# A hybrid of convolution gates, attentions and experts on one core: the choice, counts and last heads at the end of the softmax attentions, and the roots and output bias of the linear attention

## The diff under test

In `attend`, the last image's heads are inverted, normalised and turned right behind their transpose rather than one step to a slot; one more image (four rather than three) has its rows normalised on ScalarE; the choice works on logits that are not multiplied by the row's root, so that it waits for no root and has 12 steps rather than 13, and the root multiplies the difference of the two top logits afterwards; the two counting products, and the small constants they need, move from `expert_sums` to the end of `attend`. In `attend_linear`, one power of 4 values replaces two of 2; the output's bias and its share in the second gate are two more products of one row each into the accumulation of the output projection, where GpSimd added the bias to the tokens and VectorE added the gate's share. In `spatial_gate`, the sums and projections of the gate weights move from the loop over the images to the chain of small steps ahead of it, and three copies of the result from VectorE to ScalarE.

```diff
@@ spatial_gate, TensorE
+                def turn_rest():
+                    pe.wait_ge(given_taken, 3)
                     nc.tensor.matmul(ps[:, 7, 384:384 + E2], consts["ones"][:], gate2[:], start=True, stop=True)
                     nc.tensor.matmul(ps[:, 7, 384 + E2:384 + E2 + E3], consts["ones"][:], gate3[:], start=True,
-                                     stop=True).then_inc(bias_turned, 1)
-                    nc.tensor.transpose(ps[:, 4, 0:128], given["wo"][2][:, 0:128], consts["ident"][:])
-                    nc.tensor.transpose(ps[:, 4, 128:256], given["o_bias"][:, 1, :], consts["ident"][:])\
-                        .then_inc(bias_turned, 1)
+                                     stop=True).then_inc(gates_summed, 1)
+                    nc.tensor.transpose(ps[:, 5, 0:128], given["wo"][2][:, 0:128], consts["ident"][:])
+                    nc.tensor.transpose(ps[:, 5, 128:256], given["o_bias"][:, 1, :], consts["ident"][:])\
+                        .then_inc(rest_turned, 1)
...
                 nc.tensor.matmul(ps[:, 0, 32:32 + IMAGES], turned[0:C2, 1, :], squeezed[:], start=True,
                                  stop=True).then_inc(small_on_pe, 1)
+                turn_rest()
                 pe.wait_ge(small_on_dve, 2)
...
                                  stop=True).then_inc(small_on_pe, 1)
+                project_gates()
...
-                    if m == 5:
-                        project_gates()
@@ spatial_gate, ScalarE
                 nc.scalar.activation(gate, ps[:, 0, 32:32 + IMAGES], ACT.Sigmoid).then_inc(small_on_act, 1)
+                take_rest()
                 act.wait_ge(small_on_dve, 3)
                 nc.scalar.activation(q_exp[:], ps[0:IMAGES, 3, 0:C2], ACT.Exp, bias=q_one[:, 0:1],
                                      accum_out=q_one[:, 1:2]).then_inc(small_on_act, 1)
...
                     if m == 3:
-                        take_rest()
+                        take_gates()
@@ spatial_gate, VectorE
                                         negate=True).then_inc(small_on_dve, 1)
+                dve.wait_ge(gates_summed, 1)
+                for i, at, gate_weight in ((1, 384, given["gate2"]), (2, 384 + E2, given["gate3"])):
+                    wide = gate_weight.shape[1]
+                    last = nc.vector.scalar_tensor_tensor(
+                        out=given["wv"][i][:, 128:128 + wide], in0=ps[:, 7, at:at + wide], scalar=-1.0 / C,
+                        in1=gate_weight[:], op0=ALU.mult, op1=ALU.add)
+                last.then_inc(gates_centred, 1)
                 dve.wait_ge(small_on_act, 2)
...
-                    if m == 7:
-                        take_gates()
@@ attend
-    LATE = 3
+    LATE = 4
...
+                nc.gpsimd.tensor_tensor(ranks["before"][:], consts["before"][:], consts["ones"][:], ALU.subtract)
+                nc.gpsimd.tensor_copy(ranks["ones"][:], consts["ones"][:]).then_inc(ranks_cast, 1)
+                nc.gpsimd.tensor_copy(ranks["number"][:], consts["tile"][:])
+                nc.gpsimd.memset(ranks["restart"][:], 1.0).then_inc(ranks_cast, 1)
...
+                pe.wait_ge(ranks_cast, 1)
+                pe.wait_ge(choice_stepped, STEPS * len(GROUPS2))
+                pe.wait_ge(max_ready, SLOTS)
+                for bank, of in ((0, "before"), (1, "ones")):
+                    nc.tensor.matmul(ps[:, bank, 0:TILES * E2].rearrange("p (e t) -> p e t", e=E2), ranks[of][:],
+                                     choice[1][:].rearrange("p t e -> p e t"), start=True, stop=True)
...
                     for g, tiles in enumerate(GROUPS2):
-                        last = tiles.stop == TILES
-                        i = s - 4 * (IMAGES + tiles.stop // 2 - 1 + (5 if last else 6))
+                        i = s - 4 * (IMAGES + tiles.stop // 2 - 1 + 5)
                         if 0 <= i < STEPS:
                             if i == 0:
                                 dve.wait_ge(logits_ready, tiles.stop // 2)
-                                dve.wait_ge(rstd_ready, IMAGES + tiles.stop // 2)
...
+                def subtract_tops():
+                    dve.wait_ge(choice_stepped, STEPS * len(GROUPS2))
+                    dve.wait_ge(rstd_ready, COUNT)
+                    top = choice[2]
+                    nc.vector.tensor_tensor(gap[:], top[:, 1, :], top[:, 0, :], ALU.subtract)\
+                        .then_inc(choice_stepped, 1)
+                    dve.wait_ge(choice_stepped, STEPS * len(GROUPS2) + 1)
+                    nc.vector.tensor_tensor(gap[:], gap[:], rstd[:, IMAGES:COUNT, :].rearrange("p n a -> p (n a)"),
+                                            ALU.mult)
...
+                    steps = runs(n - 3) and n - 3 < COUNT - 1
                     if j == 0:
                         if runs(n - 3):
                             turn_heads(n - 3)
+                            if n - 3 == COUNT - 1:
+                                invert_sums(n - 3)
+                                normalise(n - 3)
+                                turn_normed(n - 3)
...
                     choose(s)
+                subtract_tops()
@@ attend_linear
+                nc.gpsimd.tensor_copy(out_bias[:, 0:C], o_bias[0:1, :])
+                nc.gpsimd.tensor_copy(out_bias[:, C:], bias_gated[0:1, :]).then_inc(bias_placed, 1)
...
+                def roots(n):
+                    pool.wait_ge(spread_in_ready, n + 1)
+                    nc.gpsimd.tensor_scalar(raised_in[:, n % 2], spread_in[:, n % 2, :, 1], LN_EPS, None, ALU.add)\
+                        .then_inc(eps_in_added, 1)
+                    pool.wait_ge(eps_in_added, n + 1)
+                    nc.gpsimd.tensor_tensor(roots_in[:, n % 4], raised_in[:, n % 2, None, :].to_broadcast([128, 2, 2]),
+                                            power[:], ALU.pow).then_inc(rstd_in_ready, 1)
...
-                def add_bias(n):
-                    pool.wait_ge(in_normed, n + 1)
-                    at = tokens[:, 2 * n:2 * n + 2, :]
-                    nc.gpsimd.tensor_tensor(at, at, o_bias[:, None, :].to_broadcast([128, 2, C]), ALU.add)\
-                        .then_inc(bias_added, 1)
...
                     if not odd and runs(n + 3):
-                        root(n + 3, spread_in, raised_in, rstd_in, spread_in_ready, eps_in_added, rstd_in_ready)
-                        nc.gpsimd.tensor_tensor(std_in[:, (n + 3) % 4], raised_in[:, (n + 3) % 2], power[:, 1],
-                                                ALU.pow).then_inc(std_in_ready, 1)
+                        roots(n + 3)
...
-                    if odd and runs(n + 2):
-                        add_bias(n + 2)
...
                     for a in range(2):
-                        mm = nc.tensor.matmul(out_part(a), normedT[:, a, :], w["o"][:], start=True, stop=True)
+                        nc.tensor.matmul(out_part(a), consts["ones"][0:1, :], out_bias[:], start=True, stop=False)
+                        mm = nc.tensor.matmul(out_part(a), normedT[:, a, :], w["o"][:], start=False, stop=True)
...
-                    dve.wait_ge(std_in_ready, n + 1)
+                    dve.wait_ge(rstd_in_ready, n + 1)
...
-                dve.wait_ge(bias_added, n + 1)
...
-                        link(nc.vector.tensor_tensor(own, own, bias_gated[:, None, :].to_broadcast(few), ALU.add))
@@ expert_sums and ordering
-STEPS = 13
+STEPS = 12
...
     def exponential(act):
-        act.wait_ge(gap_ready, 1)
         if taken == 2:
-            nc.scalar.activation(first[:], first[:], ACT.Exp).then_inc(exp_ready, 1)
+            nc.scalar.activation(first[:], gap[:], ACT.Exp).then_inc(exp_ready, 1)
...
     def order(dve):
-        dve.wait_ge(counted, 1)
...
-                cast_constants(pool)
...
                 turn_weights(range(4))
-                count(pe)
                 turn_weights(range(4, E2))
...
-                choose(dve)
                 order(dve)
```

More of the change, by code:

```diff
@@ L130, in spatial_gate @@
         bias_taken = sem("bias_taken")
+        gates_summed = sem("gates_summed")
+        gates_centred = sem("gates_centred")
+        rest_turned = sem("rest_turned")
         rest_taken = sem("rest_taken")
@@ L286, in take_rest, with take_gates @@
                 def take_rest():
-                    act.wait_ge(bias_turned, 2)
-                    nc.scalar.activation(rest[:].rearrange("p i c -> p (i c)"), ps[:, 4, 0:256],
+                    act.wait_ge(rest_turned, 1)
+                    nc.scalar.activation(rest[:].rearrange("p i c -> p (i c)"), ps[:, 5, 0:256],
                                          ACT.Copy).then_inc(rest_taken, 1)
+                def take_gates():
+                    act.wait_ge(gates_projected, 1)
+                    nc.scalar.activation(given["wo"][1][:, 128:128 + E2], ps[:, 4, 256:256 + E2], ACT.Copy)
+                    nc.scalar.activation(given["wo"][2][:, 128:128 + E3], ps[:, 4, 288:288 + E3], ACT.Copy)
+                    nc.scalar.activation(given["bias_gated"][:], ps[:, 4, 288 + E3:288 + 2 * E3], ACT.Copy)
```

(52 more changed lines are left out.)

28 lines of the change are left out of this document (10 added, 18 removed).

## What the kernel has to compute

```python
x = x + L0_conv(_gn(x))                        # channel and spatial gates
x = L1_conv(x, W_fc, b_fc, W_last, b_last)     # softmax attention, 16 images of 256 tokens, 8 heads
t = _to_tokens(x)                              # 4096 tokens of 128
t = t + L2_attn(_ln_t(t), Wq, Wk, Wv, Wo)      # causal softmax attention, window of 64
t = t + L2_ffn(_ln_t(t), gate_weight, w1, w2)  # 16 experts, top 2, mean of the hidden rows by expert
t = t + L3_attn(_ln_t(t), Wq, Wk, Wv, Wo, bo)  # causal linear attention
t = t + L3_ffn(_ln_t(t), Ws, bs, W1, b1, W2, b2)  # 8 experts, top 1

# in L2_ffn:
gate_logits = x @ gate_weight.T
top_vals, top_idx = jax.lax.top_k(gate_logits, TOP_K)
routing_w = softmax(top_vals)
mask = any(top_idx[:, :, None] == arange(E), axis=1)
counts = sum(mask, axis=0)
h_mean = einsum('tef,te->ef', silu(x @ w1), mask) / maximum(counts, 1)
out = einsum('tk,tkd->td', routing_w, (h_mean @ w2)[top_idx])

# in L3_attn:
q = relu(x @ Wq) + eps; k = relu(x @ Wk) + eps
d_inv = 1.0 / einsum('bhnd,bhnd->bhn', q, cumsum(k))
out = einsum('bhnd,bhnde,bhn->bhne', q, ctx, d_inv) @ Wo + bo
```

## Where the time went without the edit

| | us |
|---|---|
| median of 3 runs | 858.41 (854.4 to 858.81) |
| the profiled execution's own time | 856.38 |
| its span in the trace | 854.6 |
| TensorE busy, of the span | 673.5 (79%) |
| VectorE busy | 619.5 (72%) |
| GpSimd busy | 444.4 (52%) |
| ScalarE busy | 407.6 (48%) |

### One profiled run, no edit

How to read it: one execution, slowest core, us unless ns; L and a number is a source line. 1 busy time by engine, 2 the same in 40 slices (tenths; PEclk the granted TensorE clock), 3 DMA queues, 4 the chain that set the end, 5 groups by cost and what they waited for, 6 DMA issues and landing times. The chain is left out here.

```text
span 854.6 us, 20823 instructions
## 1 busy us (share of the span) xinstructions
PE 673.5 (79%) x6993; PEld 504.0 (59%) x6993; DVE 619.5 (72%) x1737; ACT 407.6 (48%) x790; POOL 444.4 (52%) x600
## 2 busy tenths in 40 slices
PE   1678899999999998987546998765978787259994
PEld 0254566666666665654436888653756565159992
DVE  4754577878877878886697888776477777647764
ACT  1543555656665455442454666511755555034432
POOL 0436012222248887887207777604767887715551
PEclk9879999999999999997657999996998999569995
DMA  7900000000000000001001222505200000122216
GB/s 210 330 31 1 3 3 2 2 3 3 2 4 3 3 22 15 15 16 32 13 0 44 54 54 54 45 1 163 64 2 11 17 14 20 53 64 70 62 47 197
DMA packets 42315, 37.37 MB, mean 44 GB/s; under 512 B 8947, under 2 KB 34536, under 8 KB 42212
## 3 DMA queue, kind: packets, MB, share of 16 engines
q1 hardware_dynamic: 35300, 24.55, 10.0%
q0 software_dynamic: 4800, 9.40, 4.9%
q10 hardware_dynamic: 2112, 2.10, 0.8%
HBM read 26.76 MB, written 9.46 MB: 42 GB/s over the span
## 5 line engine op out<-in xcount | busy, mean ns | idle before, releaser
L934 DVE TENSOR_REDUCE attend_negmax<-ps 128x4 f32<-128x1024 f32 (+1 forms) x128 | 139.5, 1090 | 74.9 <-PE ps L738 74.3
L869 ACT ACTIVATE attend_prob<-ps 128x1024 f32<-128x1024 f32 (+1 forms) x128 | 110.9, 867 | 139.4 <-PE ps L748 139.4
L738 PE MATMUL ps<-attend_key,attend_query 32*128 32x256 f32 (+2 forms) x1024 | 124.8, 360 | 13.2 <-DVE attend_negmax L934 12.1
L748 PE MATMUL ps<-attend_query,attend_key 32*128 32x256 f32 (+2 forms) x1024 | 125.9, 362 | 1.6 <-ACT attend_prob L869 1.6
L738 PEld LDWEIGHTS ps<-attend_key,attend_query 32*128 32x128 f32 x1024 | 79.6, 184 | 53.8 <-issue 46.0
L1907 POOL DMA_INDIRECT sums_xs<-table,sums_source x79 | 76.7, 971 | 56.5 <-DVE sums_source L1839 32.7
L748 PEld LDWEIGHTS ps<-attend_query,attend_key 32*128 32x128 f32 x1024 | 89.0, 186 | 2.9 <-issue 2.8
L1622 PE MATMUL ps<-sums_xT,sums_own 128*128 128x128 f32 x632 | 84.3, 281 | 0.0
L1622 PEld LDWEIGHTS ps<-sums_xT,sums_own 128*128 128x128 f32 x632 | 78.9, 196 | 0.0
L664 POOL TENSOR_SCALAR attend_raised<-attend_spread 128x2 f32<-128x2 f32 x32 | 7.4, 232 | 126.3 <-DVE attend_spread L994 126.3
L2140 POOL DMA_INDIRECT outputs<-expert_y,expert_token x39 | 37.9, 972 | 50.3 <-DVE expert_y L2246 46.4
(11 more groups left out here) (367 smaller groups left out, 1593.5 us busy)
## 6 DMA issues: line engine op xcount, KB each, us to landing
attend_query<-attend_negmaxT SPq DMA_DIRECT2D x512, 0.5 KB
w<-in_L_ffn_w SPq DMA_DIRECT2D x1, 4096.0 KB, 27.9
expert_xs<-slots SPq DMA_DIRECT2D x39, 64.5 KB, 1.9
x<-in_x ACTq DMA_DIRECT2D x4, 512.0 KB, 7.3
table<-rows SPq DMA_DIRECT2D x16, 128.0 KB
experts<-in_L_ffn_W SPq DMA_DIRECT2D x1, 2048.0 KB, 9.0
experts<-in_L_ffn_W SPq DMA_DIRECT2D x4, 512.0 KB, 10.0
rows<-outputs SPq DMA_DIRECT2D x8, 256.0 KB, 5.2
```

Source lines behind the costliest of these rows:

```text
L738: return nc.tensor.matmul(ps[:, SCORE + i, at:at + width], query[rows, n % 3, odd, a * 128:(a + 1) * 128], key[rows, n % 3, odd, from_:fro ...
L748: return nc.tensor.matmul(ps[:, KEY_SCORE + i, at:at + width], key[rows, n % 3, odd, b * 128:(b + 1) * 128], query[rows, n % 3, odd, from_ ...
L869: nc.scalar.activation(of_pair(t // 4, t % 4)[:, :, 0:wide], ps[:, KEY_SCORE:KEY_SCORE + 2, 0:wide], ACT.Exp).then_inc(prob_ready, 1)
L934: last = nc.vector.tensor_reduce(out=negmax[:, s % 2, 0:4].rearrange("p (a r) -> p r a", a=2), in_=ps[:, SCORE:SCORE + 2, 0:2 * width].rea ...
```

## Measured

New time over old: 0.9766, so faster.

The changed kernel took 837.07 us (median of 4 runs, 835.66 to 838.44) beside 856.4 us of the kernel before on the same chip: a ratio of 0.9766, 95% interval 0.9737 to 0.9795, about 19 us faster by the medians and 20 by the ratio. The forecast was 847 us, with a range of 839 to 854.

A forecast was written before the change was run, and what follows sets the result against it. A serial chain, with no engine full, bounds the softmax attentions' end, and mutual waits of VectorE and GpSimd the linear attention; 6.5 + 5 - 0.5 = 11 us off 858.4 gives 847 us, range 839 to 854.

The forecast's parts named there:

- The linear attention: Linear attention: a shorter GpSimd order, with less contention for VectorE, wins 0.3 us an image net, 5 us.
- GpSimd's time saved: Linear attention: GpSimd loses an addition of 0.724 us for each of 16 images.
- TensorE's extra products: Linear attention: TensorE gains 64 matmul records at 326 ns or less, up to 1.3 us an image, partly overlapped.
- Less contention for VectorE: Linear attention: named beside the shorter GpSimd order as part of the 0.3 us an image, with no size of its own.
- The softmax attentions' end: End of the softmax attentions: a chain through mask, heads, projection, choice and counts shortens, so VectorE's scan starts 6.5 us earlier.
- the end of the last mask: Softmax attentions' end: 1.82 us of row normalising leaves, two small steps of about 0.5 us come, 1.2 us won.
- the last projection: Softmax attentions' end: last heads no longer go by slots; 1.5 us won of TensorE's 2.67 us idle.
- the choice's end: Softmax attentions' end: the choice loses a 0.43 us wait for a root and a 0.33 us step, together 0.8 us.
- From the choice's end to the scan of the counts: Softmax attentions' end: two counts of 1.10 us, then the next block, after the choice; scan near 414.9 us.
- The gates: Gates: a copy ahead of the exponential holds back its 1.28 us table load, the loop gets lighter; 0.5 us lost.
- The merged power, counted as nothing: Linear attention: merging the powers was given no gain in the sum.
- The strongest way of ending slower: Linear attention: one-row products add their full 21 us and GpSimd's relief is only idle time; about 873 us; slower given 0.04.

## Review

### Why the prediction was wrong

The direction was right, the size was not: 11 us were forecast and 19 came. Step by step:

**The linear attention was mis-sized, 5 us forecast, 12 measured, and that is the error.** The forecast set GpSimd's time saved (0.72 us an image for the bias addition) against TensorE's extra products (up to 1.3 us an image) and took 0.3 us an image as the balance. Both sides of that sum were the wrong quantity.

- The main cause is that GpSimd holds VectorE up less, not that GpSimd has less to do. Two runs show it: an addition of the same size put back where the bias had been, on a tile that nobody reads, cost about 10 us (ratio 0.9879, 0.9854 to 0.9904, beside 0.9766); a power of the same length in the same place cost 0.8 us, which the intervals don't tell from nothing (0.9775, 0.9758 to 0.9791). On one chip the two took 848.24 and 839.82 us. GpSimd was busy for 111.9 and 111.2 us of the linear attention in the two, VectorE for 103.8 and 95.9.
- The way of it, from the timelines: beside the addition, VectorE's two row operations (the normalising of an image's tokens) took 0.92 to 1.02 us and not 0.60, and 1.78 us in three images of the kernel before in which GpSimd's causal mask followed at once. The small operations of 0.19 us behind them, steps of the choice of experts, then came later (0.75 us after the start of GpSimd's scatter of rows with the idle addition, 0.48 with the power), and one of them stood for 1.5 to 1.8 us until the mask behind the scatter was over. In the kernel before, the row operations had a mean of 557 ns (348 after) and one small addition 989 ns (192 after). These two groups are 13.0 us of VectorE in a stretch that became 12.0 us shorter.
- This agrees in kind with the Trainium skill's page "SBUF — State Buffer", section "SBUF: two separate sides": VectorE in a two-port mode or with two inputs in SBUF shares a port pair with GpSimd, as an exclusive lock for a whole instruction. The mask cases fit it in their end, each held operation ending 0.05 to 0.07 us after the mask. The power does not: by that section an operation of GpSimd that reads SBUF would hold the pair, and beside a power of 0.69 us the two row operations took their usual 0.60. The measurement decides.
- TensorE's one-row products were taken as a cost, and a good part of the gain hangs on them, by luck. They are 16.4 us of TensorE, and without them VectorE waited 7.3 and not 17.7 us for the values' projection; but with neither the products nor the addition the kernel was 8 us slower than the changed one (0.986, 0.9818 to 0.9903), some 4 us faster than with the bias back on GpSimd (0.9904, 0.9868 to 0.9941, so the intervals overlap). The row operations kept their 345 ns there, but the small additions met the mask again (876 ns). In its trace the scores for the mask were done 0.4 us after the scatter in front of it began; with the products they came 1.0 us after it, and the choice had passed. Neither the change nor the forecast aimed at that.
- What stays open is TensorE's clock. Over the linear attention it was granted 0.90 before and 0.93 after, and 0.89 without the products. In the kernel before it was 0.91, a mix of the levels of 2.4 and 1.2 GHz, from 628 to 668 and from 688 to 708 us, with TensorE busy for 16.1 to 16.8 us of every 20; in the changed kernel it was 1.00, all at 2.4 GHz, from 600 to 700 us, with TensorE busy for 19.4 to 20.0. If TensorE had set the pace throughout those 60 us, the difference would be worth some 5 us (an estimate, 0.09 of 60). No run separated the clock from the holds, so it may be a part of the 12 us or a consequence of them.

**The forecast could have seen what was at stake.** The row operation at 557 ns beside its sister at 344, and an addition at 989 ns where most neighbours of the same shape took under 200, stood in the groups by line of the kernel before. "Less contention for VectorE" was named without its price, and those rows priced the contention at some 13 us. They did not say how much of it would go: without the addition and without the products the 989 ns were still 876.

**The softmax attentions' end had the right chain, with one step much too small:** 6.5 us forecast, 7.8 measured. Counted from the attentions' start, the end of the last mask came 0.8 us sooner (1.2 forecast, though 1.82 less 0.5 is 1.3), the last projection another 1.4 (1.5), and the choice's end another 2.1 (0.8): the choice began 1.24 us after the projection's end and not 2.94, as no root is waited for any more and the choice of the group before is already over at 405.02 us, where its last steps stood in between until 411.02. From the choice's end to the scan of the counts it took 2.40 and not 5.83 us, 3.4 us won (3.0 forecast).

**The gates cost 1.2 us and not 0.5.** The copy ahead of the exponential held its table load back as forecast: the exponential came 4.70 us after the pooled sums and not 3.02. The projections of the gates at the chain's end added half a microsecond (the first sigmoid of the loop over the images came 10.02 us after the pooled sums and not 7.80), and the lighter loop gave 1.0 us back. The load itself took 1.28 us, as the Trainium skill's page "ScalarE: Activation LUTs", section "What ACT_TABLE_LOAD costs", has it (about 1283 ns). The drain of about 1380 ns that the same section adds to it did not show: the exponential began 0.02 us after the load's end.

**The merged power, counted as nothing,** cost about 2 us when undone (0.9787, 0.9757 to 0.9817), which the intervals don't tell from nothing. In that kernel's trace three small operations of the choice stood until the mask's end, though GpSimd had no addition.

**The strongest way of ending slower,** 873 us with the products' full 21 us on the path, had their price right in kind and their effect wrong: TensorE grew by 9.9 us in the linear attention and the stretch shrank by 12.0.

Over the kernels the linear attention's length goes with VectorE's busy time rather than GpSimd's, and not with TensorE's (us in the profiled executions). It does so loosely: with the idle addition it is 6.8 us longer than without the products, at nearly the same VectorE time. The last column counts the small operations of the choice that began in the scatter's record and stood until the mask behind it was over.

| kernel | ratio to before | length | VectorE | GpSimd | TensorE | held |
|---|---|---|---|---|---|---|
| before | 1 | 155.0 | 109.8 | 116.9 | 116.6 | 4 |
| changed | 0.9766 | 143.0 | 95.0 | 100.7 | 126.5 | 0 |
| changed, idle power on GpSimd | 0.9775 | 146.4 | 95.9 | 111.2 | 127.6 | 0 |
| changed, two powers for one | 0.9787 | 146.8 | 97.8 | 105.9 | 127.8 | 3 |
| changed, without the products | 0.9860 | 149.3 | 102.9 | 101.0 | 116.8 | 5 |
| changed, idle addition on GpSimd | 0.9879 | 156.1 | 103.8 | 111.9 | 131.4 | 3 |
| changed, bias back on GpSimd | 0.9904 | 156.0 | 112.7 | 111.8 | 115.9 | 5 |
| changed, linear attention as before | 0.9914 | 157.1 | 111.1 | 116.8 | 117.5 | 5 |

### What to carry to other kernels

Before pricing an operation by its own duration, look in the groups by line for the same operation and shape at two different means: the surplus, times the count, is what neighbours on other engines may cost. It is what is at stake and not what removing one neighbour gives back: here, with the addition gone, the operation met the mask as before until TensorE's order had changed too. Where VectorE and GpSimd each keep a fixed order, a stretch of 0.4 us can push a 0.2 us operation into a wait of 1.5 us, so a shift in either direction, even less work, can cost more than it saves. A filler of the same length without the suspected traffic tells time from contention.

### What was not expected of the hardware

- GpSimd's power on 128x2 values takes about 0.72 us and held up none of VectorE's row operations: beside it a pair took 0.59 to 0.61 us in eleven images of the kernel with the idle power, and 0.60 to 0.61 us in all sixteen images of the kernel before. An addition of 128x256, 0.72 us as well, stretched them to 0.92 to 1.02 us a pair where the two stood side by side for 0.57 us or more.
- An operation of VectorE can be held by a mask whose record has not begun: at 686.43 us of the kernel before, at 676.91 with the idle addition and at 660.69 without the products, it started inside the record of the scatter ahead of the mask, 0.62, 0.40 and 0.58 us before the mask began, and ended 0.06 to 0.07 us after it.
- Which operations are held can be read from the eight traces. Where a mask follows a scatter at once, 103 small operations of the choice with both inputs in SBUF began in between; 25 were held and 78 took their 0.16 to 0.21 us. Each of the 25 began 0.52 us or more after the scatter, and 0.13 us or more after ScalarE had finished the scores that the mask works on. Each of the 78 began at most 0.36 us after the scatter, or no later than 0.08 us after the scores. So the hold goes with a mask that is ready to go behind a scatter. No run moved the scores alone, so this is a pattern and not a test.
- One power of 4 values a row took 1.05 us where two of 2 took 0.71 and 0.70, so merging saved a quarter and not half.
- A product of one row took as long as one of 128 rows: 337 and 342 ns a record.
